# The last two tiles of an expert layer handed on in halves, and additions of loaded quarters at other places

## What was changed

For the last two tiles (37 and 38) the down products of the two halves go to two PSUM banks, with a semaphore for the first half; the bias is added and the gate applied to each half alone, and each send waits for its own half, with a `carry_wait` of its own. `add_pair(0)` and `add_rows(0)` come one tile earlier and `add_pair(1)` a little earlier in the last step. `add_rows(1)` moves behind the last tile's `out_y` and waits until GpSimd's last small operation is done. `add_pair(2)` and `add_rows(2)` move ahead of the wait for all sends.

```diff
+HALVED = 2
...
+        def halved(h, q):
+            return max(UNROLL * h + q - (NT - HALVED) + 1, 0) if isinstance(h, int) else 0
+        def y_bank(h, q, a):
+            if halved(h, q) and a:
+                return (psX, Y_T)[q % 2]
+            return psY[q % 2]
...
             def send(h, q):
-                pool.wait_ge(y_gated, UNROLL * h + (q + 1))
-                carry_wait(UNROLL * h + (q + G - (1 if isinstance(h, int) and UNROLL * h + q < ROWS_AT else 0)))
+                if halved(h, q):
+                    pool.wait_ge(y_half_gated, halved(h, q))
+                    carry_wait(UNROLL * h + q + G + halved(h, q) - 1)
+                else:
+                    pool.wait_ge(y_gated, UNROLL * h + (q + 1))
+                    carry_wait(UNROLL * h + (q + G - (1 if isinstance(h, int) and UNROLL * h + q < ROWS_AT else 0)))
                 for a in range(2):
+                    if halved(h, q) and a:
+                        pool.wait_ge(y_gated, UNROLL * h + (q + 1))
+                        carry_wait(UNROLL * h + q + G + halved(h, q))
                     pool.indirect_dma_start(...)
...
             def gate(h, q):
+                if halved(h, q):
+                    act.wait_ge(y_half_added, halved(h, q))
+                    nc.scalar.activation(yo[:, q, 0], yb[:, q % 2, 0], ACT.Copy, scale=gq[:, q, 0:1]).then_inc(y_half_gated, 1)
+                    act.wait_ge(y_added, UNROLL * h + (q + 1))
+                    nc.scalar.activation(yo[:, q, 1], yb[:, q % 2, 1], ACT.Copy, scale=gq[:, q, 1:2]).then_inc(y_gated, 1)
+                    return
...
             def out_y(h, q):
+                if halved(h, q):
+                    dve.wait_ge(y_gated, UNROLL * h + (q - 1))
+                    for a, (done, added, n) in enumerate(((y_half_ps, y_half_added, halved(h, q)), (y_ps, y_added, UNROLL * h + (q + 1)))):
+                        dve.wait_ge(done, n)
+                        nc.vector.tensor_tensor(yb[:, q % 2, a], ps[:, y_bank(h, q, a), a * D:(a + 1) * D],
+                                                b2_row[:, bass.ds(e * D, D)], ALU.add).then_inc(added, 1)
+                    return
...
             def step(h, q):
                 info(h, q)
-                if isinstance(h, int) and UNROLL * h + q == NT - 1:
-                    add_pair(1)
                 if exists(h, q - 1):
                     out_y(*shifted(h, q, -1))
...
-                      NT - 2: (lambda: add_pair(0),), NT - 1: (lambda: add_rows(0),)}
+                      NT - 3: (lambda: add_pair(0),), NT - 2: (lambda: add_rows(0),), NT - 1: (lambda: add_pair(1),)}
...
             steps(dve, step, between)
+            out_y(LAST, NT - UNROLL * LAST - 1)
+            dve.wait_ge(pool_held, 1 + G + NT + HALVED)
             add_rows(1)
-            out_y(LAST, NT - UNROLL * LAST - 1)
-            all_sent(dve)
             for n in range(2, len(PIECES)):
+                if n == 3:
+                    all_sent(dve)
                 add_pair(n)
                 add_rows(n)
...
-                        last = nc.tensor.matmul(ps[:, psY[q % 2], a * D:(a + 1) * D], hT[:, q % 2, j, a * P:(a + 1) * P],
+                        last = nc.tensor.matmul(ps[:, y_bank(h, q, a), a * D:(a + 1) * D], hT[:, q % 2, j, a * P:(a + 1) * P],
                                                 w2[:, bass.ds(e * H + j * D, D)], start=(j == 0), stop=(j == HB - 1))
+                    if halved(h, q) and a == 0:
+                        last.then_inc(y_half_ps, 1)
                 last.then_inc(y_ps, 1)
```

More of the change, by code:

```diff
@@ L259, in build @@
         h_ps, h_gelu, spares_set, spares_out = sem("h_ps"), sem("h_gelu"), sem("spares_set"), sem("spares_out")
+        y_half_ps, y_half_added, y_half_gated = sem("y_first_half_ps"), sem("y_first_half_added"), sem("y_first_half_gated")
         y_ps, y_added, y_gated, row_info = sem("y_ps"), sem("y_added"), sem("y_gated"), sem("row_info")
```

## The computation

```python
def _L0_ffn_ref(x, Wr, br, ln_g, ln_b, W1, b1, W2, b2):
    ...
    probs = jax.nn.softmax(xt @ Wr + br, axis=-1)
    top_p, top_idx = jax.lax.top_k(probs, TOP_K)          # TOP_K = 2
    weights = top_p / top_p.sum(axis=-1, keepdims=True)
    ...
    h = jax.nn.gelu(jnp.einsum('end,edh->enh', xe, W1) + b1[:, None, :], approximate=False)
    y = jnp.einsum('enh,ehd->end', h, W2) + b2[:, None, :]
    sel = jnp.take_along_axis(jnp.transpose(y, (1, 0, 2)), top_idx[:, :, None], axis=1)
    out = (weights[:, :, None] * sel).sum(axis=1)
...
x = x + _L0_ffn_ref(_layernorm(x, axis=-1)[None], ...)[0]
```

## Where the time went without the edit

| | |
|---|---|
| time, median of 3 (lowest to highest) | 449.53 us (449.42 to 451.23) |
| time of the profiled execution | 449.6 us |
| its span | 447.6 us |
| TensorE busy | 93% of the span |
| VectorE busy | 77% |
| ScalarE busy | 71% |
| GpSimd busy | 54% |
| GpSimd's 78 indirect sends | 78.0 us, mean 1000 ns |
| last send issued at | 436.01 us |
| loads of the last pieces issued from | 438.40 us |

### One profiled run, no edit

One profiled execution on the slowest core, in us unless ns is written; L12 is line 12 of the kernel. 1 busy time (PEld: TensorE's weight loads), 2 busy tenths in 40 slices (PEclk: granted clock), 3 DMA queues, 4 the chain that ended last, 5 costly groups with the idle time before them and its releaser, 6 DMA issues.

```text
span 447.6 us, 8802 instructions
## 1 busy us (share of the span) xinstructions
PE 416.7 (93%) x2160; PEld 281.4 (63%) x2161; DVE 345.9 (77%) x1066; ACT 318.0 (71%) x610; POOL 240.0 (54%) x437
## 2 busy tenths in 40 slices
PE   5789999999999999999999999989998999999950
PEld 4534445455455555445455445479998999999950
DVE  4889999899888888888888898877876455555554
ACT  2388976875775865786766763478987999999940
POOL 5047214164266154564557357367578888666680
PEclk9999999999999999999999999999999999999995
DMA  8999999999897999989797941122254333223765
GB/s 308 392 387 351 329 376 252 342 378 389 329 316 257 294 338 294 336 245 322 265 356 237 301 145 28 34 59 80 60 139 133 86 94 88 77 77 90 246 223 196
DMA packets 62387, 103.49 MB, mean 231 GB/s; under 512 B 5894, under 2 KB 19880, under 8 KB 62344
## 3 DMA queue, kind: packets, MB, share of 16 engines
q1 hardware_dynamic: 56656, 91.49, 61.8%
q0 software_dynamic: 4848, 9.94, 6.6%
q10 hardware_dynamic: 840, 1.57, 0.9%
HBM read 89.50 MB, written 13.48 MB: 230 GB/s over the span
## 4 chain that ended last, share of the span: by engine, by line
PE 68%; DMA 7%; DVE 5%; ACT 5%; SPq 5%; issue 4%; POOL 3%; ACTq 1%; DVEq 0%; POOLq 0%
PE psum L1319 42%; PE psum L1418 9%; PE psum L1375 8%; PE psum L1305 5%; DMA x_rows<-in_x 3%; SPq L331 2%; DMA routed_rows<-payload,slot 2%; PE psum L1363 1%; DVE p_buf L1115 1%; POOL results L596 1%; PE psum L1343 1%; ACT hidden_T L770 1%; ACT tile_T_high L758 1%; PE psum L1331 1%; DMA adj_ring<-results 1%
## 5 line engine op out<-in xcount | busy, mean ns | idle before, releaser
L1319 PE MATMUL psum<-p_buf,x_norm_and_ones 128*128 128x512 f32 x512 | 239.7, 601 | 3.5 <-DVE p_buf L1115 3.5
L1115 DVE SCALAR_TENSOR_TENSOR p_buf<-beta_row,right_weight,psum 128x512 f32<-128x512 f32 x256 | 185.3, 742 | 15.3 <-PE psum L1319 11.5
L1319 PEld LDWEIGHTS psum<-p_buf,x_norm_and_ones 128*128 128x128 f32 x512 | 89.7, 191 | 84.4 <-issue 59.9
L612 ACT ACTIVATE mask_ring<-adj_ring 128x1024 uint8<-128x1024 f32 x128 | 126.4, 1050 | 14.6 <-DMA adj_ring<-in_adj 14.5
L596 POOL DMA_INDIRECT results<-y_out,tile_dest x78 | 78.0, 1000 | 21.2 <-issue 17.8
L1418 PE MATMUL psum<-wide,hidden_T 128*128 x624 | 76.0, 275 | 0.1
L512 POOL DMA_INDIRECT routed_rows<-payload,slot x64 | 63.2, 988 | 19.2 <-issue 19.1
L1418 PEld LDWEIGHTS psum<-wide,hidden_T 128*128 128x128 f32 x624 | 72.9, 191 | 0.3 <-issue 0.3
L1375 PE MATMUL psum<-tile_T_high,w_of_tile 128*128 128x256 f32 x312 | 64.7, 290 | 0.0
L770 ACT ACTIVATE hidden_T<-psum,ln_and_b_columns 128x256 f32<-128x256 f32 x156 | 60.6, 468 | 1.1 <-PE psum L1375 0.5
L1305 PEld LDWEIGHTS psum<-ident,mask_ring 128*128 128x128 f32 x256 | 32.3, 142 | 35.8 <-issue 31.3
(11 more groups left out here) (212 smaller groups left out, 435.3 us busy)
## 6 DMA issues: line engine op xcount, KB each, us to landing
adj_ring<-in_adj SPq DMA_DIRECT2D x64, 1024.0 KB, 9.3
tile_rows<-routed_rows SPq DMA_DIRECT2D x39, 130.0 KB, 2.2
wide<-in_L_gnn_context SPq DMA_DIRECT2D x8, 512.0 KB, 7.5
x_rows<-in_x SPq DMA_DIRECT2D x4, 512.0 KB, 12.3
wide<-in_L_ffn_W SPq DMA_DIRECT2D x1, 2048.0 KB, 15.9
x_norm_and_ones<-results SPq DMA_DIRECT2D x4, 512.0 KB, 5.4
left_row<-left_rows SPq DMA_DIRECT2D x7, 256.0 KB, 8.7
results<-y_out,tile_dest POOLq DMA_INDIRECT x78
```

The lines of the kernel that those rows point to most:

```text
L612: last = nc.scalar.activation(mring[:, n % RING, at], ring[:, n % RING, at], ACT.Sign)
L1115: nc.vector.scalar_tensor_tensor(pbuf[:, b % DEEP], beta_row[:, g % 2], wv[:, b:b + 1], turned_mask(b), ALU.max, ALU.mult).then_inc(masked, 1)
L1319: nc.tensor.matmul(ps[:, SUMS + g % 2], xh[:, b], pbuf[:, b % DEEP], start=(b == 0), stop=(b == NB - 1)).then_inc(p_free, 1)
```

## Measured

Run time went up by 0.68%.

| | before | after |
|---|---|---|
| time, median of 11 runs each (lowest to highest) | 449.86 us (449.42 to 451.23) | 452.64 us (451.44 to 454.59) |
| ratio to before, 95% interval | | 1.0068 (1.0051 to 1.0086) |
| span of the profiled execution | 447.6 us | 450.7 us |
| last send: start, duration | 436.01, 0.96 us | 436.27, 1.96 us |
| loads of pieces 3 and 4 issued | 438.40 | 440.69 |

The change made the kernel slower, by 0.68% (about 3.1 us; the medians are 2.8 us apart), outside the forecast's 448.7 to 451.0 us. The runs after fall in two groups, six from 451.4 to 452.6 and five from 453.9 to 454.6 us; the profile is of the slowest run of the lower group, so what adds two more in the upper group isn't seen in it.

The account below looks back on a forecast made before the run. GpSimd's sends were taken to bound the kernel where the change acts. The terms +0.15 - 0.8 + 0.9 + 0.3 - 0.2 came to about +0.3 us, so 449.8 us, between 448.7 and 451.0.

Parts of the forecast that it names:

- The store of piece 2: At the end: piece 2's additions leave the end but were hidden behind loading; its store leaves the last stores' way, -0.2 us.
- The overlaps cleared: Before tile 37: VectorE additions no longer stretch GpSimd's operations, about -0.3 us at 430.43 and up to -0.6 before it.
- one tile forward: The first addition only moves a tile ahead and stretches GpSimd there, so nothing is won by it.
- The store of piece 1: At the end: 512 KB store moves from 432 to about 437 us, across the last send's landing and the loads, +0.2 to +0.6.
- The held send: Last send: piece 1's row addition starts 0.1 us ahead and holds it for most of 1.22 us, about +0.9 us.
- The halves: Last two tiles: earlier halves find GpSimd busy and gain nothing; two added small operations cost about +0.15 us.
- low case: Strongest way to a faster time: no send held by an addition starting just before, overlaps cleared in full; 448.6 us.

Follow-up runs that it names:

- the early additions put back: The changed kernel with the additions of pieces 0 and 1 back where the kernel before had them, its end kept: 452.05 us, ratio 1.0055.
- the halves alone: The kernel before with only the last two tiles split in halves, every addition of a loaded quarter where it was: 449.03 us, ratio 0.9989.
- both stores in place: The changed kernel with piece 1's row addition before the last bias, and an idle addition and piece 2's row addition behind all sends: 450.35 us, ratio 1.0017.
- the end put back: The changed kernel with add_rows(1) ahead of the last tile's bias and piece 2's additions behind all sends again: 450.29 us, ratio 1.0010.

## Review

### Why the prediction was wrong

**The main cause.** The end of the kernel is a chain: last send, its landing, loads of the last 1 MB, two additions, the last stores. It grew from 11.6 to 14.4 us, and the kernel from 449.86 to 452.64. With the last part of the change undone it took 450.29 us; with only the two 512 KB stores of finished pieces back where they were, 450.35. So most of the loss (452.64 to 450.35, 2.3 us; 1.9 us of the end in the traces) is that one store was put beside the last send's landing, where before it had been over by then, and the other right behind the last loads, where before it came 2.7 us later. Each store leaves when the row addition of its piece is done. The row addition of piece 1 was moved behind the last tile's bias and a wait, and its store left 5.4 us later (431.97 to 437.40 us); the additions of piece 2 were taken out of the end, and their store left earlier, against the loads. Both then shared the DMA engines with transfers that the end waits for.

**The store of piece 2: wrong sign, a step that failed, and the largest miss.** The prediction said that it "leaves the last stores' way: -0.2". It asked where the store no longer was and not where it went. With its additions done ahead of time it is issued at 441.60 us, 0.9 us behind the first of the last loads, and shares the engines with them: their slowest landing goes from 4.8 us to 5.7, and VectorE waits for the fourth piece too. With this store put back behind the loads by an idle addition and the row addition (the store of piece 1 early in both kernels) the time fell from 452.24 to 450.35 us, the end from 13.6 to 12.5 us and the slowest landing from 5.9 to 4.7 us. So it cost 1.1 us by the traces and 1.8 us by the ratios. Why it costs so much stays open: from the loads' issue to the addition of piece 4 the engines were busy for 0.80 of the time and moved 236 GB/s, before 0.79 and 264 GB/s, and the bytes that had passed differ by 0.08 MB only. Nor could the additions taken out bring anything: before, VectorE stood idle for 1.29 us behind them until piece 3 was loaded. That part the prediction had right.

**The overlaps cleared: forecast -0.8 us, measured nothing, the second step that failed.** The last send started 14.58 us behind tile 34's small operation on GpSimd before, and 14.97 after. The prediction took -0.3 us at the send that had been stretched to 1.27 us, and 0.31 came (0.96). It took up to -0.6 ahead of that, for which it shows no row, and 0.08 came (a send of 1.06, now 0.98). And it held that the first addition moves "one tile forward" with nothing won. There 0.78 us were won (a small operation of 1.14 us, now 0.36), but more was lost: the addition's data wasn't there, and VectorE waited 1.87 us for the load, up to 423.12 us, with the bias of tile 35 behind it. GpSimd idled 1.88 us for that tile in place of 0.82, and 0.37 us for the next in place of nothing. With the early additions put back the same stretch took 14.45 us and the kernel 452.05 instead of 452.64 (the intervals of the ratios overlap). Under the old end the early additions cost about 0.9 us (ratio 1.0010 against the 0.9989 of the halves alone, intervals overlapping): the load was waited for as well, and the row addition of piece 1 held a send for 1.54 us.

**The store of piece 1: right mechanism, size too small.** Moved from 432 to 437 us, it was put at +0.2 to +0.6 us. In the traces the loads were issued 2.46 us behind the last send's end with the late store and 1.42 with the early one, 1.0 us; a kernel with the late store and without the addition beside the send had 2.24 against 1.43. The end as a whole grew by 0.6 to 0.8 us. The medians don't resolve this part. The prediction had the store cross the loads too; it landed 2.9 us behind its issue, before the loads were issued, so only the landing was delayed.

The Trainium skill says in "DMA: Bandwidth & Descriptors", section "Queues, rings and completion order", that each DMA engine serves the queues that have work in turn, a packet at a time. The traces fit it for the landing: a store of 512 KB on ScalarE's queue delays a scattered send of GpSimd's by 0.8 to 1.0 us. No trace here shows the turns themselves.

**The held send: right in the traces, +0.9 forecast, 1.0 measured.** Whenever VectorE's addition of two operands in memory began 0.12 us ahead of the last send, that send took 1.96 us, in four kernels, whichever piece was added; without it, 0.96 to 0.99 us. With both stores in place the held send was what was left of the end's loss: 12.5 us against 11.6. The times don't resolve it: 450.35 us with the send held, 450.29 with the end put back.

The Trainium skill, "SBUF — State Buffer", section "SBUF: two separate sides", says that VectorE and GpSimd share a pair of ports as an exclusive lock, that a VectorE operation with two inputs in SBUF takes it too against a GpSimd operation that reads SBUF, and that whoever starts first has it for the whole instruction while the other is blocked. The trace agrees where the addition is first: a send that began 0.12 us behind it took 1.96 us. It doesn't where the send is first: a send that began at 426.27 us took 0.98 us, and the addition that began 0.11 us behind it took its usual 1.21 us and wasn't blocked.

**The halves: right.** Forecast nothing but +0.15 us; alone they gave 0.9989 of the time (0.9977 to 1.0002). GpSimd sends without a pause from tile 36 on, a send of 128 rows each 1.3 us, and both halves of the last tile lie ready over 3 us before they are sent.

**The sum.** Forecast +0.3 us, measured +3.1 by the ratio; a loss of over 0.5% had been given a chance of 0.06. By single profiles: +0.4 us ahead of the last send, +0.9 for the held send, +0.8 for the store of piece 1, +1.1 for that of piece 2. These are differences along one row of kernels, so they add up to the span's growth of 3.1 us by themselves (3.2, less 0.1 ahead of tile 34) and don't confirm it. The prediction's low case, 448.6 us, doesn't come out of its terms: with no held send and the overlaps in full they give about 448.9. Against the forecast the store of piece 2 missed by 1.3 us, the overlaps with the halves' small operations by 1.0, the store of piece 1 by 0.5, the held send by nothing. The second group of the change's run times, 2 us higher, isn't explained.

### What to carry to other kernels

When work is taken out of a kernel's end, ask what it had been holding back: here each row addition was the gate of a 512 KB store, and 2.5 us of additions that cost no time had kept piece 2's store behind most of the loads that everything waited for. Ask of work moved forward whether its data is there at the new place, and whether it blocks an in-order queue if not. And to hand data on in finer parts pays only where the receiver is idle: if it works without a pause to the end, its rate sets the end.

### What the runs showed of the hardware that was not expected

- A VectorE addition of two operands in memory (128x1024, 1.22 us) and an indirect send of GpSimd: started 0.12 us behind the addition, the send takes 1.96 us and ends 0.85 us behind the addition's end (438.23 against 436.15 + 1.23); started 0.11 us ahead of it, 0.98 us, and then the addition isn't held either (1.21 us). A tenth of a microsecond in the order of two starts is worth a whole one. A second addition, begun while the send was on its way (437.29), held it no further.
- 512 KB of stores beside a 1 MB load raised the load's slowest landing from 4.8 to 5.7 us, and the store itself took 6.5 us to land, against 3.8 when it was issued 2.7 us behind the loads. For 1.2 us from 1.5 us behind the loads' issue on, the DMA engines moved 172 GB/s with the store beside the loads (442.20 to 443.40 us) and 273 GB/s without it (439.90 to 441.10 us), busy for 0.95 and 0.93 of the time. What lowers the rate isn't shown.
- An addition that does nothing, 1.23 us on VectorE, and what it held back made a kernel faster: with it, and the row addition, behind all sends the kernel took 450.35 us, and without 452.24.
